# A token recurrence computed in three chunks of 12 tokens with sums over lags, in place of 64 scans

## Chip, cores and metric

The kernel runs on 1 core of one Trainium2 chip. The metric is the device time of one execution in microseconds; the time before is the median of 3 runs.

## What is computed

A vision tower: patch tokens, a recurrent attention (wkv6) and a mixture of 8 experts, then a differential attention and a mixture of 32 experts. 32 images of 37 tokens, 256 channels. The change acts on the recurrence alone (16 heads of size 16):

```python
def _wkv6(r, k, v, w, u):
    wd = jnp.exp(-jnp.exp(w))
    rT, kT, vT, wT = (a.transpose(1, 0, 2, 3) for a in (r, k, v, wd))

    def step(S, ins):
        r_t, k_t, v_t, w_t = ins
        kv = jnp.einsum('bhi,bhj->bhij', k_t, v_t)
        y_t = jnp.einsum('bhi,bhij->bhj', r_t, S + u[None, :, :, None] * kv)
        return (w_t[..., None] * S + kv, y_t)
    S0 = jnp.zeros((r.shape[0], H, HS, HS), r.dtype)
    _, ys = jax.lax.scan(step, S0, (rT, kT, vT, wT))
    return ys.transpose(1, 0, 2, 3)
```

## The kernel before

The kernel is a sequence of phases; a barrier of all engines stands between two phases, so no phase overlaps the next but for transfers started ahead. Channels lie on partitions (2 halves of 128, each 8 heads of 16), tokens of all images in a row along the free axis (4 streams of 8 images, 296 tokens each). `phase_tokens` embeds, normalises, mixes and projects, and leaves r, k, the decay w, and v as two parts (hi, lo); it also puts the u term (the bonus) into y. `phase_scan` then takes each of the 16 value columns of a head in turn, for each of 4 spans of 592 tokens: TensorE repeats the column of v over the head's 16 rows, VectorE multiplies by k and runs the scan over time, GpSimd multiplies the state by r, and TensorE sums over the head's rows into PSUM; VectorE adds that to y after 16 columns. Buffers are four deep, so the four engines work on different columns at once. The next phase starts with the normalisation of y.

Of the kernel before, what the change touches and what calls it, by code (L numbers as in the profile page):

```python
# [14 lines left out]
F32 = mybir.dt.float32  # L15
# [6 lines left out]
P = 128  # L22
# [203 lines left out]
def phase_tokens(nc, c):  # L226
    with ExitStack() as ctx:
# [15 lines left out]
        vf = [sb(f"vf{s}", [P, KH, CH]) for s in S2]  # L243
# [5 lines left out]
        head_ones = sb("head_ones", [P, P])  # L249
# [12 lines left out]
        v_hi_done, v_lo_done = sem("v_hi_done"), sem("v_lo_done")  # L262
# [7 lines left out]
        with nc.Block() as block:  # L270
            @block.sync
            def _(sp):
# [9 lines left out]
                for dst, src in ((w_lora[:, :, :], d["w_lora"]),  # L282
                                 (w_lora2[:, :], d["w_lora2"]), (w_rkv[:, :, :, :], d["w_rkv"]),
                                 (w_decay[:, :, :], d["w_decay"]), (w_decay2[:, :], d["w_decay2"]),
                                 (head_ones[:, :], d["head_ones"])):
                    sp.dma_start(dst, src).then_inc(consts_loaded, 16)
# [9 lines left out]
                sp.dma_start(c.red[:, :, :], d["red"]).then_inc(c.scan_tables_loaded, 16)  # L296
# [8 lines left out]
            def _(pe):  # L305
# [74 lines left out]
                for s in S2:  # L380
                    pe.wait_ge(ruk_ready, n[s])
                    for m in range(KH):
                        last = pe.matmul(c.ps[s][:, m, 0:CH], head_ones[:, :], mixed[s][:, m, :], start=True, stop=True)
                    last.then_inc(bonus_mm, 1)

            @block.vector
            def _(dve):
# [67 lines left out]
                for s in S2:  # L455
                    dve.wait_ge(bonus_mm, n[s])
                    dve.wait_ge(v_lo_done, n[s])
                    dve.wait_ge(decay_done, n[s])
                    dve.tensor_tensor(c.y[:, :, at[s]], c.ps[s][:, :, 0:CH], vf[s][:, :, :],
                                      ALU.mult).then_inc(bonus_done, 1)  # L460

            @block.scalar
            def _(act):
# [21 lines left out]
                for f, dst in ((1, c.k), (2, None), (3, c.r)):  # L485
                    for s in S2:
                        act.wait_ge(proj_ready, f * STREAMS + s + 1)
                        out = vf[s][:, :, :] if dst is None else dst[:, :, at[s]]
                        if f == 2:

                            act.activation(c.hi[:, :, at[s]], c.ps[s][:, :, 0:CH], ACT.Copy).then_inc(v_hi_done, 1)
                        act.activation(out, c.ps[s][:, :, 0:CH], ACT.Copy).then_inc(evacuated, 1)

            @block.gpsimd
            def _(pool):
# [13 lines left out]
                for s in S2:  # L509
                    pool.wait_ge(evacuated, 2 * STREAMS + s + 1)  # L510
                    pool.wait_ge(v_hi_done, s + 1)
                    pool.tensor_tensor(c.lo[:, :, at[s]], vf[s][:, :, :],
                                       c.hi[:, :, at[s]].bitcast(F32), ALU.subtract).then_inc(v_lo_done, 1)
# [4 lines left out]
def phase_scan(nc, c):  # L518
# [3 lines left out]
    SPAN = 2 * CH  # L522
    BANKS = 3
    KV_FREE = 4
    SLOTS = 4
    with ExitStack() as ctx:
        sb = lambda name, shape, dt=F32: ctx.enter_context(nc.sbuf_tensor(name, shape, dt))
        sem = c.sem
        kv = [sb(f"kv{b}", [P, SPAN]) for b in range(SLOTS)]
        state = [sb(f"state{b}", [P, SPAN]) for b in range(SLOTS)]  # L530
        rs = [sb(f"rs{b}", [P, SPAN]) for b in range(SLOTS)]
        sel = sb("sel_r", [P, HS, P], F32R)
        pv = [ctx.enter_context(nc.psum_tensor(f"pv{b}", [P, 2, 512], F32)) for b in range(BANKS)]
        py = ctx.enter_context(nc.psum_tensor("py", [P, 2, 512], F32))
        v_out, kv_ready, scanned, rs_ready, summed, y_done = (
            sem("v_out"), sem("kv_ready"), sem("scanned"), sem("rs_ready"), sem("summed"), sem("y_done"))
        sel_ready, w_zeroed = sem("sel_ready"), sem("w_zeroed")
        flat = lambda t: t[:, :, :].rearrange("p k n -> p (k n)")
        HALVES = KH * TOK // SPAN
        bank = lambda j: 1 if j == HS - 1 else j % BANKS  # L540

        def halves(eng, body):

            body(0, True, False)
            with eng.Fori(0, HALVES - 2) as it:
                body(it + 1, False, False)
            body(HALVES - 1, False, True)

        with nc.Block() as block:
            @block.tensor  # L550
            def _(pe):
                pe.wait_ge(sel_ready, 16)
                pe.wait_ge(c.scan_tables_loaded, 16)

                def repeat_v(i, j):

                    held = max([x for x in range(j) if bank(x) == bank(j)] or
                               [x - HS for x in range(HS) if bank(x) == bank(j)])
                    pe.wait_ge(kv_ready, i * HS + (held + 1 + KV_FREE))
                    for q in range(2):  # L560
                        for a, part in enumerate((c.hi, c.lo)):
                            at = i * SPAN + q * CH
                            last = pe.matmul(pv[bank(j)][:, q, 0:CH], sel[:, j, :],
                                             flat(part)[:, at:at + CH] if isinstance(at, int) else flat(part)[:, bass.ds(at, CH)],
                                             start=(a == 0), stop=(a == 1))
                    last.then_inc(v_out, 1)

                def reduce_rows(i, j):
                    pe.wait_ge(rs_ready, i * HS + (j + 1 + SLOTS))
                    if j == 0:  # L570
                        pe.wait_ge(y_done, i + 1)
                    for q in range(2):
                        last = pe.matmul(py[:, q, 0:CH], c.red[:, j, :], rs[j % SLOTS][:, q * CH:(q + 1) * CH],  # L573
                                         start=(j == 0), stop=(j == HS - 1))
                    last.then_inc(summed, 1)

                def body(i, first, last):

                    for j in range(HS):
                        if j + 2 < HS:  # L580
                            repeat_v(i, j + 2)
                        elif not last:
                            repeat_v(i + 1, j + 2 - HS)
                        if j > 0:
                            reduce_rows(i, j - 1)
                        elif not first:
                            reduce_rows(i - 1, HS - 1)
                    if last:
                        reduce_rows(i, HS - 1)

                repeat_v(0, 0)
                repeat_v(0, 1)
                halves(pe, body)

            @block.vector
            def _(dve):
                dve.sem_inc(kv_ready, KV_FREE)
                dve.sem_inc(y_done, 1)
                dve.sem_inc(summed, SLOTS)
                dve.memset(c.w[:, :, :].rearrange("p k (b t) -> p (k b) t", t=SEQ)[:, :, 0:1], 0.0).then_inc(w_zeroed, 1)  # L600
                dve.wait_ge(w_zeroed, 1)
                span = lambda t, i: (flat(t)[:, i * SPAN:(i + 1) * SPAN] if isinstance(i, int)
                                     else flat(t)[:, bass.ds(i * SPAN, SPAN)])
                by_bank = lambda ap: ap.rearrange("p (q n) -> p q n", q=2)

                def times_k(i, j):
                    dve.wait_ge(v_out, i * HS + (j + 1))
                    dve.tensor_tensor(by_bank(kv[j % SLOTS][:, :]), pv[bank(j)][:, :, 0:CH], by_bank(span(c.k, i)),
                                      ALU.mult).then_inc(kv_ready, 1)

                def take_y(i):
                    dve.wait_ge(summed, i * HS + (HS + SLOTS))
                    dve.tensor_tensor(by_bank(span(c.y, i)), py[:, :, 0:CH], by_bank(span(c.y, i)), ALU.add).then_inc(y_done, 1)

                def body(i, first, last):
                    for j in range(HS):
                        if j + 1 < HS:
                            times_k(i, j + 1)
                        elif not last:
                            times_k(i + 1, 0)  # L620
                        dve.wait_ge(kv_ready, i * HS + (j + 1 + KV_FREE))
                        dve.wait_ge(rs_ready, i * HS + (j + 1))
                        dve.tensor_tensor_scan(state[j % SLOTS][:, :], span(c.w, i), kv[j % SLOTS][:, :], 0.0,  # L623
                                               op0=ALU.mult, op1=ALU.add).then_inc(scanned, 1)
                        if j == 1 and not first:
                            take_y(i - 1)
                    if last:
                        take_y(i)

                times_k(0, 0)  # L630
                halves(dve, body)

            @block.gpsimd
            def _(pool):

                pool.dma_start(sel[:, :, :], c.dram["sel"]).then_inc(sel_ready, 16)

# [1426 lines left out]
```

## Time and profile before

| | before |
|---|---|
| time, median of 3 runs | 1182.86 us (1178.73 to 1185.69) |
| profiled execution: time, span | 1186.35 us, 1184.6 us |
| TensorE matmul busy over the span | 1019.3 us (86%) |
| VectorE busy | 657.3 us (55%) |
| ScalarE busy | 276.8 us (23%) |
| GpSimd busy | 355.5 us (30%) |
| VectorE busy in 150 to 200 us | 48.56 of 50 us |
| TensorE matmul busy in 150 to 200 us | 35.23 of 50 us, granted clock 0.97 |

Busy times are sums over stages with different limits; the last two rows are of a stretch inside the recurrence. The recurrence is the stretch between two barriers whose first and last instructions are among the rows below.

### The profile page before, as it was taken

The page shows a single profiled execution, that of the slowest core. Times are in us where ns is not written, and L with a number is a line of the kernel's source. Part 1 is how long each engine was busy: PE and PEld are TensorE (multiplying, and loading weights), DVE is VectorE, ACT ScalarE, POOL GpSimd, SP SyncE. Part 2 cuts the span into 40 slices and gives each one's busy share as a digit, 9 for nine tenths or more (in the row PEclk, how much of TensorE's full clock was granted, in tenths as well). Part 3 has the DMA queues.
Part 4 walks back from the last instruction along what each step waited for, and adds up shares of the span by engine and source line. Part 5 has one row for each costly group of instructions (what it writes and reads, how often), then busy time and mean ns, then how long its engine had stood idle before and what let it go on. Part 6 is the DMA issues. An engine that isn't in the chain of part 4 may idle for free. (4 is left out here: it accounts for less than half of the span.)

```text
span 1184.6 us, 15969 instructions
## 1 busy us (share of the span) xinstructions
PE 1019.3 (86%) x6027; PEld 900.9 (76%) x6027; DVE 657.3 (55%) x963; ACT 276.8 (23%) x456; POOL 355.5 (30%) x267
## 2 busy tenths in 40 slices
PE   8999576767795999999699678597599999999997
PEld 6756455555574999999587567586599999999997
DVE  1733699999657112111130699714567676767664
ACT  0332000000111211111043455311232333233321
POOL 0034544444202354544200144503113132323220
PEclk9789799998875999999789898778699999999999
DMA  8000100000006999998300000100332324242411
GB/s 290 6 1 1 36 1 0 1 0 1 24 1 237 341 328 326 331 324 271 62 1 1 1 1 0 55 1 1 115 107 96 122 80 135 68 135 67 135 41 41
DMA packets 23046, 111.99 MB, mean 95 GB/s; under 512 B 4534, under 2 KB 12406, under 8 KB 17112
## 3 DMA queue, kind: packets, MB, share of 16 engines
q0 software_dynamic: 8880, 62.40, 15.5%
q1 hardware_dynamic: 14120, 48.96, 12.3%
q8 instruction: 32, 0.52, 0.2%
q14 instruction: 14, 0.11, 0.0%
HBM read 103.81 MB, written 7.53 MB: 94 GB/s over the span
## 5 line engine op out<-in xcount | busy, mean ns | idle before, releaser
L573 PE MATMUL py<-rs,red 128*128 128x296 f32 x256 | 88.6, 474 | 52.3 <-POOL rs L648 43.4
L623 DVE TENSOR_TENSOR_SCAN state<-w,kv 128x592 f32<-128x592 f32 x64 | 123.1, 1925 | 0.0
L1479 PE MATMUL moe_pu<-hi,moe_whi 128*128 128x392 f32 (+1 forms) x408 | 107.5, 345 | 4.7 <-DVE moe_wlo L1537 4.7
L648 POOL TENSOR_TENSOR rs<-state,r 128x576 f32<-128x576 f32 x64 | 79.4, 1242 | 98.4 <-PE py L573 67.3
L1479 PE MATMUL moe_pu<-hi,moe_wlo 128*128 128x392 f32 (+1 forms) x408 | 107.1, 344 | 0.0
L1479 PE MATMUL moe_pu<-lo,moe_whi 128*128 128x392 f32 (+1 forms) x408 | 107.0, 344 | 0.0
L573 PEld LDWEIGHTS py<-rs,red 128*128 128x128 f32 x256 | 48.7, 210 | 75.2 <-POOL rs L648 56.0
L1302 DVE TENSOR_SCALAR moe_yb<-moe_ps,row_gates 128x256 f32<-128x256 f32 x26 | 12.6, 483 | 160.7 <-PE moe_ps L1225 160.7
L1213 PE MATMUL moe_ps<-moe_xt,moe_wt_area 128*128 128x128 f32 x832 | 99.0, 278 | 0.0
L1213 PEld LDWEIGHTS moe_ps<-moe_xt,moe_wt_area 128*128 128x128 f32 x832 | 97.0, 195 | 0.1
L1225 PE MATMUL moe_ps<-moe_wt_area,moe_hid 128*128 128x256 f32 x416 | 93.9, 379 | 0.0
L1445 POOL CAST moe_whi<-raw 128x1536 fp32r<-128x1536 f32 x16 | 23.5, 1469 | 232.2 <-PE moe_pd L1492 212.2
L1559 DVE TENSOR_TENSOR moe_hlo<-moe_hid,moe_hhi 128x784 fp32r<-128x784 f32 (+1 forms) x51 | 65.2, 1279 | 47.4 <-ACT moe_hhi L1529 47.4
L1553 DVE TENSOR_TENSOR moe_act_out<-moe_pu,moe_act_out 128x392 f32<-128x392 f32 (+1 forms) x102 | 57.4, 564 | 53.3 <-PE moe_pu L1479 52.9
L1225 PEld LDWEIGHTS moe_ps<-moe_wt_area,moe_hid 128*128 128x128 f32 x416 | 77.1, 190 | 9.4
L1479 PEld LDWEIGHTS moe_pu<-hi,moe_whi 128*128 128x128 f32 x408 | 75.7, 190 | 5.0 <-DVE moe_wlo L1537 5.0
L1479 PEld LDWEIGHTS moe_pu<-hi,moe_wlo 128*128 128x128 f32 x408 | 75.8, 190 | 0.0
L1479 PEld LDWEIGHTS moe_pu<-lo,moe_whi 128*128 128x128 f32 x408 | 75.7, 189 | 0.0
L1527 ACT ACTIVATE moe_act_out<-moe_pu 128x392 f32<-128x392 f32 (+1 forms) x102 | 50.8, 500 | 98.6 <-PE moe_pu L1479 98.4
L1529 ACT ACTIVATE moe_hhi<-moe_hid 128x784 fp32r<-128x784 f32 (+1 forms) x51 | 44.0, 863 | 127.7 <-DVE moe_hid L1557 127.7
L1447 POOL TENSOR_TENSOR moe_wlo<-raw,moe_whi 128x1536 fp32r<-128x1536 f32 x16 | 65.5, 4093 | 1.3
L1352 ACT ACTIVATE moe_hid<-moe_ps 128x512 f32<-128x512 f32 x52 | 31.1, 597 | 146.7 <-PE moe_ps L1213 146.6
(306 smaller groups left out, 1922.7 us busy)
## 6 DMA issues: line engine op xcount, KB each, us to landing
moe_spread<-gate_rows SPq DMA_DIRECT2D x17, 1184.0 KB, 6.5
raw<-in_moe SPq DMA_DIRECT2D x17, 768.0 KB, 7.7
x_rows<-raw SPq DMA_DIRECT2D x5, 256.0 KB, 2.2
moe_wt_area<-sums SPq DMA_DIRECT2D x5, 256.0 KB, 5.1
red<-in_red SPq DMA_DIRECT2D x1, 1024.0 KB, 10.0
sel_r<-in_sel POOLq DMA_DIRECT2D x1, 1024.0 KB, 5.4
raw<-in_wqkv SPq DMA_DIRECT2D x1, 1024.0 KB, 5.3
r<-in_patches SPq DMA_DIRECT2D x2, 432.0 KB, 4.9
```

The source lines that it names most:

```text
L573: last = pe.matmul(py[:, q, 0:CH], c.red[:, j, :], rs[j % SLOTS][:, q * CH:(q + 1) * CH], start=(j == 0), stop=(j == HS - 1))
L623: dve.tensor_tensor_scan(state[j % SLOTS][:, :], span(c.w, i), kv[j % SLOTS][:, :], 0.0, op0=ALU.mult, op1=ALU.add).then_inc(scanned, 1)
L648: pool.tensor_tensor(im(rs[j % SLOTS])[:, :, 1:SEQ], im(state[j % SLOTS])[:, :, 0:SEQ - 1], rv[:, :, 1:SEQ], ALU.mult).then_inc(rs_ready, 1)
L1213: last = pe.matmul(pu[b % 2][j // 4][:, j % 4, :], up_at(wt[b % WB], k, j), xt[b % 2][:, k, :], start=(k == 0), stop=(k == KH - 1))
L1225: last = pe.matmul(pd[b % 2][:, 0:C], hid[b % 2][:, j, :], down_at(wt[b % WB], j), start=(j == 0), stop=(j == UP - 1))
L1352: act.activation(hid[b % 2][:, 4 * q:4 * q + 4, :], pu[b % 2][q][:, :, :], ACT.Silu).then_inc(hid_ready, 1)
L1447: pool.tensor_tensor(wlo[b][:, :], raw[b][:, 0:WIDTH], whi[b][:, :].bitcast(F32), ALU.subtract).then_inc(split_done, 1)
L1479: last = pe.matmul(pu[j][:, 0:w], up_at(wt[b], k, j), xt[:, k, at], start=(n == 0), stop=(n == 5))
L1527: act.activation(o[:, j, 0:w], pu[bank][:, 0:w], ACT.Silu).then_inc(act_done, 1)
L1529: act.activation(hhi[q][:, :, 0:w], hid[q][:, :, 0:w], ACT.Copy).then_inc(hi_ready, 1)
L1553: dve.tensor_tensor(act_out[q][:, a, 0:w], pu[2 * a + 1][:, 0:w], act_out[q][:, a, 0:w], ALU.mult).then_inc(multiplied, 1)
L1559: dve.tensor_tensor(hlo[q][:, :, 0:w], hid[q][:, :, 0:w], hhi[q][:, :, 0:w].bitcast(F32), ALU.subtract).then_inc(hid_split, 1)
```

## The change

The 37 tokens are one start token and three chunks of 12. Inside a chunk the output is a sum over lags d = 1 to 11: r times the decays carried between the two tokens times k, summed over the head's channels by a matmul with a block matrix of ones, times v, added to y. The first chunk also takes a term from token 0. Between chunks the state is an outer product of decayed keys and values (keys and values turned by TensorE transposes, ScalarE copies them out), masked to the diagonal blocks of the heads (VectorE for odd batches, ScalarE for even ones, one operation per head) and applied to the faded r by a matmul. The pieces of the lag sums and the 32 batches of states are interleaved by `due`. v stays whole in `c.v`: the two-part split on ScalarE and GpSimd, the tables `sel` and `red` and their loads go, and a small `head_mask` is loaded. GpSimd has only two memsets left in this phase.

```diff
@@ phase_tokens
-                for f, dst in ((1, c.k), (2, None), (3, c.r)):
+                for f, dst in ((1, c.k), (2, c.v), (3, c.r)):
                     for s in S2:
                         act.wait_ge(proj_ready, f * STREAMS + s + 1)
-                        out = vf[s][:, :, :] if dst is None else dst[:, :, at[s]]
-                        if f == 2:
-                            act.activation(c.hi[:, :, at[s]], c.ps[s][:, :, 0:CH], ACT.Copy).then_inc(v_hi_done, 1)
-                        act.activation(out, c.ps[s][:, :, 0:CH], ACT.Copy).then_inc(evacuated, 1)
+                        act.activation(dst[:, :, at[s]], c.ps[s][:, :, 0:CH], ACT.Copy).then_inc(evacuated, 1)
...
-                for s in S2:
-                    pool.wait_ge(evacuated, 2 * STREAMS + s + 1)
-                    pool.wait_ge(v_hi_done, s + 1)
-                    pool.tensor_tensor(c.lo[:, :, at[s]], vf[s][:, :, :],
-                                       c.hi[:, :, at[s]].bitcast(F32), ALU.subtract).then_inc(v_lo_done, 1)
@@ phase_scan is removed, phase_wkv takes its place
+def phase_wkv(nc, c):
+    LEN, CHUNKS_T = 12, 3
+    ROWS = KH * IMAGES
+    HALF = ROWS // 2
+    BLK = 32
+    GROUPS = HALF // 4
+    BATCHES = 2 * GROUPS * 2
+    APPLY_LAG = 3
+    EARLY = 6
+    YGROUP = 8
+    QB, AB, ZB = 3, 2, 2
+    MBUF = 6
+    HEADS_P = P // HS
     with ExitStack() as ctx:
+        sb = lambda name, shape, dt=F32: ctx.enter_context(nc.sbuf_tensor(f"wkv_{name}", shape, dt))
+        sem = lambda name: c.sem(f"wkv_{name}")
+        by_row = lambda t: t[:, :, :].rearrange("p k (b t) -> p (k b) t", t=SEQ)
+        r, k, w, v, y = (by_row(t) for t in (c.r, c.k, c.w, c.v, c.y))
+        carried = sb("carried", [P, ROWS, CHUNKS_T, LEN])
+        reach = sb("reach", [P, ROWS, CHUNKS_T, LEN])
+        left = sb("left", [P, ROWS, 2, LEN])
+        whole = sb("whole", [P, ROWS, 2])
+        faded = sb("faded", [P, ROWS, CHUNKS_T, LEN])
+        keys = [sb(f"keys{i}", [P, ROWS, BLK]) for i in range(2)]
+        v_pad = keys[1]
+        keys_t = [sb(f"keys_t{i}", [P, GROUPS, C]) for i in range(2)]
+        v_t = sb("v_t", [P, GROUPS, C])
+        q = [sb(f"q{i}", [P, CHUNKS_T * HALF * (LEN - 2)]) for i in range(QB)]
+        z = [sb(f"z{i}", [P, CHUNKS_T * HALF * (LEN - 2)]) for i in range(ZB)]
+        state = [sb(f"state{i}", [P, 4, P]) for i in range(MBUF)]
+        pa = [ctx.enter_context(nc.psum_tensor(f"wkv_pa{i}", [P, 1024], F32)) for i in range(AB)]
+        po = [ctx.enter_context(nc.psum_tensor(f"wkv_po{i}", [P, 512], F32)) for i in range(2)]
+        pys = [ctx.enter_context(nc.psum_tensor(f"wkv_py{i}", [P, 512], F32)) for i in range(2)]
+        padded, left_step, reach_step, keys_step, keys_ready, faded_ready = (
+            sem("padded"), sem("left_step"), sem("reach_step"), sem("keys_step"), sem("keys_ready"), sem("faded_ready"))
+        q_ready, summed, z_ready, y_added, r_carried = sem("q_ready"), sem("summed"), sem("z_ready"), sem("y_added"), sem("r_carried")
+        v_copied = sem("v_copied")
+        masked_act, masked_dve = sem("masked_act"), sem("masked_dve")
+        turned, turned_done, outer_out, applied, state_added = (
+            sem("turned"), sem("turned_done"), sem("outer_out"), sem("applied"), sem("state_added"))
+        def spans(t, rows, cs, first, length):
+            return t[:, rows, 1:1 + CHUNKS_T * LEN].rearrange("p r (c x) -> p c r x", x=LEN)[:, cs, :, first:first + length]
+        both = [slice(0, HALF), slice(HALF, ROWS)]
+        pieces = [(1, both[h], slice(i, i + 1)) for i in range(CHUNKS_T) for h in range(2)]
+        pieces += [(d, both[h], slice(0, CHUNKS_T)) for d in range(2, LEN) for h in range(2)]
+        pieces += [(LEN, slice(0, ROWS), slice(0, 1))]
+        NP = len(pieces)
+        size = lambda n: (pieces[n][2].stop - pieces[n][2].start) * (pieces[n][1].stop - pieces[n][1].start) * width(n)
+        width = lambda n: LEN - pieces[n][0] if pieces[n][0] < LEN else LEN
+        def view(t, n):
+            d, rows, cs = pieces[n]
+            return t[:, 0:size(n)].rearrange("p (c r x) -> p c r x", c=cs.stop - cs.start, x=width(n))
+        due = lambda slot: EARLY + (slot + 1) * (NP - EARLY) // (BATCHES + APPLY_LAG)
+        state_after = [due(YGROUP * (i + 1) - 1 + APPLY_LAG) for i in range(BATCHES // YGROUP)]
+        def batch(i):
+            group, rest = divmod(i, YGROUP)
+            bound, b = divmod(rest, 4)
+            return group // 2, [group % 2 * 4 + j for j in range(4)], bound, b
         with nc.Block() as block:
             @block.tensor
             def _(pe):
                 pe.wait_ge(c.scan_tables_loaded, 16)
+                def turn(n):
+                    if n < GROUPS:
+                        g, source = n, v_pad
+                        pe.wait_ge(v_copied, 1)
+                    else:
+                        g, source = (n - GROUPS) // 2, keys[(n - GROUPS) % 2]
+                        pe.wait_ge(keys_ready, 1)
+                    if n >= 4:
+                        pe.wait_ge(turned_done, n // 2 - 1)
+                    for half in range(2):
+                        last = pe.transpose(po[n // 2 % 2][:, (n % 2) * C + half * P:(n % 2) * C + (half + 1) * P],
+                                            source[:, half * HALF + 4 * g:half * HALF + 4 * g + 4, :].rearrange("p r x -> p (r x)"), c.ident_p[:, :])
+                    if n % 2:
+                        last.then_inc(turned, 1)
+                def wait_masked(i):
+                    if i % 2:
+                        pe.wait_ge(masked_dve, i // 2 + 1)
+                    else:
+                        pe.wait_ge(masked_act, (i // 2 + 1) * HEADS_P)
+                def outer(i):
+                    half, gs, bound, b = batch(i)
+                    pe.wait_ge(turned_done, 3 * GROUPS // 2 - (i == 0))
+                    if i >= 2:
+                        wait_masked(i - 2)
+                    rows = slice(BLK * b, BLK * b + (LEN + 1, 2 * LEN + 1)[bound])
+                    for j, g in enumerate(gs):
+                        last = pe.matmul(po[i % 2][:, j * P:(j + 1) * P], keys_t[bound][rows, g, half * P:(half + 1) * P],
+                                         v_t[rows, g, half * P:(half + 1) * P], start=True, stop=True)
+                    last.then_inc(outer_out, 1)
+                def apply(i):
+                    half, gs, bound, b = batch(i)
+                    group = i // YGROUP
+                    pe.wait_ge(faded_ready, 1)
+                    wait_masked(i)
+                    if i % YGROUP == 0 and group >= 2:
+                        pe.wait_ge(state_added, group - 1)
+                    for j, g in enumerate(gs):
+                        at = (j * 4 + b) * 2 * LEN + bound * LEN
+                        last = pe.matmul(pys[group % 2][:, at:at + LEN], state[i % MBUF][:, j, :],
+                                         faded[:, half * HALF + 4 * g + b, bound + 1, :], start=True, stop=True)
+                    last.then_inc(applied, 1)
+                def head_sums(n):
+                    pe.wait_ge(q_ready, n + 1)
+                    if n >= AB:
+                        pe.wait_ge(z_ready, n - AB + 1)
+                    for at in range(0, size(n), 512):
+                        end = min(size(n), at + 512)
+                        last = pe.matmul(pa[n % AB][:, at:end], c.head_ones[:, :], q[n % QB][:, at:end], start=True, stop=True)
                     last.then_inc(summed, 1)
+                for n in range(GROUPS):
+                    turn(n)
+                head_sums(0)
+                head_sums(1)
+                done = 2
+                for n in range(GROUPS, 3 * GROUPS):
+                    turn(n)
+                    if n % 4 == 3:
+                        head_sums(done)
+                        done += 1
+                for slot in range(BATCHES + APPLY_LAG):
+                    if slot < BATCHES:
+                        outer(slot)
+                    if slot >= APPLY_LAG:
+                        apply(slot - APPLY_LAG)
+                    while done < due(slot):
+                        head_sums(done)
+                        done += 1
             @block.vector
             def _(dve):
+                steps = LEN - 1
+                def leave(p):
+                    if p == LEN - 1:
+                        dve.memset(left[:, :, :, p], 1.0).then_inc(left_step, 1)
+                        return
+                    dve.wait_ge(left_step, LEN - 1 - p)
+                    dve.tensor_tensor(left[:, :, :, p], left[:, :, :, p + 1],
+                                      w[:, :, 2 + p:2 + p + LEN + 1:LEN], ALU.mult).then_inc(left_step, 1)
+                def arrive(p):
+                    if p == 0:
+                        dve.memset(reach[:, :, :, 0], 1.0).then_inc(reach_step, 1)
+                        return
+                    dve.wait_ge(reach_step, p)
+                    dve.tensor_tensor(reach[:, :, :, p], reach[:, :, :, p - 1],
+                                      w[:, :, p:p + 2 * LEN + 1:LEN], ALU.mult).then_inc(reach_step, 1)
+                def multiply(n):
+                    d, rows, cs = pieces[n]
+                    if n >= QB:
+                        dve.wait_ge(summed, n - QB + 1)
+                    if d == 1:
+                        source = spans(r, rows, cs, 1, LEN - 1)
+                    elif d < LEN:
+                        dve.wait_ge(r_carried, 2 * (d - 2) + (n % 2) + 1)
+                        source = carried[:, rows, cs, d:LEN].rearrange("p r c x -> p c r x")
+                    else:
+                        dve.wait_ge(faded_ready, 1)
+                        source = faded[:, :, 0, :].unsqueeze(1)
+                    other = spans(k, rows, cs, 0, LEN - d) if d < LEN else \
+                        k[:, :, 0:1].to_broadcast([P, ROWS, LEN]).unsqueeze(1)
+                    dve.tensor_tensor(view(q[n % QB], n), source, other, ALU.mult).then_inc(q_ready, 1)
+                def carry(d, h):
+                    rows = both[h]
+                    if d == 1:
+                        source = spans(r, rows, slice(0, CHUNKS_T), 2, LEN - 2)
+                    else:
+                        dve.wait_ge(r_carried, 2 * (d - 2) + h + 1)
+                        source = carried[:, rows, :, d + 1:LEN].rearrange("p r c x -> p c r x")
+                    dve.tensor_tensor(carried[:, rows, :, d + 1:LEN].rearrange("p r c x -> p c r x"), source,
+                                      spans(w, rows, slice(0, CHUNKS_T), 1, LEN - d - 1), ALU.mult).then_inc(r_carried, 1)
+                def times_v(n):
+                    d, rows, cs = pieces[n]
+                    dve.wait_ge(summed, n + 1)
+                    if n >= ZB:
+                        dve.wait_ge(y_added, n - ZB + 1)
+                    other = spans(v, rows, cs, 0, LEN - d) if d < LEN else \
+                        v[:, :, 0:1].to_broadcast([P, ROWS, LEN]).unsqueeze(1)
+                    dve.tensor_tensor(view(z[n % ZB], n), view(pa[n % AB], n), other, ALU.mult).then_inc(z_ready, 1)
+                def add_y(n):
+                    d, rows, cs = pieces[n]
+                    dve.wait_ge(z_ready, n + 1)
+                    if n:
+                        dve.wait_ge(y_added, n)
+                    target = spans(y, rows, cs, d, LEN - d) if d < LEN else y[:, :, 1:1 + LEN].unsqueeze(1)
+                    dve.tensor_tensor(target, view(z[n % ZB], n), target, ALU.add).then_inc(y_added, 1)
+                def mask(i):
+                    dve.wait_ge(outer_out, i + 1)
+                    if i >= MBUF:
+                        dve.wait_ge(applied, i - MBUF + 1)
+                    dve.tensor_tensor(state[i % MBUF][:, :, :], po[i % 2][:, :].rearrange("p (b n) -> p b n", n=P),
+                                      over_halves(c.head_ones[:, :], 4), ALU.mult).then_inc(masked_dve, 1)
+                def add_state(i, n):
+                    dve.wait_ge(applied, YGROUP * (i + 1))
+                    dve.wait_ge(y_added, n)
+                    target = y[:, 16 * i:16 * (i + 1), 1 + LEN:SEQ]
+                    dve.tensor_tensor(target, pys[i % 2][:, 0:16 * 2 * LEN].rearrange("p (r x) -> p r x", x=2 * LEN), target,
+                                      ALU.add).then_inc(state_added, 1)
+                    dve.wait_ge(state_added, i + 1)
+                for p in range(LEN):
+                    leave(LEN - 1 - p)
+                    arrive(p)
+                    if p in (2, 5, 8):
+                        multiply(p // 3)
+                dve.wait_ge(left_step, LEN)
+                dve.tensor_tensor(whole[:, :, :], left[:, :, :, 0], w[:, :, 1:LEN + 2:LEN], ALU.mult).then_inc(keys_step, 1)
+                dve.wait_ge(padded, 1)
+                dve.wait_ge(turned, GROUPS // 2)
+                dve.tensor_tensor(keys[0][:, :, 1:LEN + 1], k[:, :, 1:LEN + 1], left[:, :, 0, :], ALU.mult).then_inc(keys_step, 1)
+                dve.tensor_tensor(keys[1][:, :, LEN + 1:2 * LEN + 1], k[:, :, LEN + 1:2 * LEN + 1], left[:, :, 1, :],
+                                  ALU.mult).then_inc(keys_step, 1)
+                dve.wait_ge(keys_step, 1)
+                dve.tensor_tensor(keys[0][:, :, 0], k[:, :, 0], whole[:, :, 0], ALU.mult).then_inc(keys_step, 1)
+                dve.wait_ge(padded, 2)
+                dve.wait_ge(keys_step, 4)
+                dve.tensor_tensor(keys[1][:, :, 0:LEN + 1], keys[0][:, :, 0:LEN + 1],
+                                  whole[:, :, 1:2].to_broadcast([P, ROWS, LEN + 1]), ALU.mult).then_inc(keys_ready, 1)
+                dve.wait_ge(reach_step, LEN)
+                dve.tensor_tensor(faded[:, :, :, :].rearrange("p r c x -> p r (c x)"), r[:, :, 1:SEQ],
+                                  reach[:, :, :, :].rearrange("p r c x -> p r (c x)"), ALU.mult).then_inc(faded_ready, 1)
+                for h in range(2):
+                    carry(1, h)
+                for n in range(NP):
+                    d, rows, cs = pieces[n]
+                    if n + QB < NP:
+                        multiply(n + QB)
+                    times_v(n)
+                    if 1 < pieces[min(n + QB, NP - 1)][0] < LEN - 1:
+                        dve.wait_ge(q_ready, n + QB + 1)
+                        carry(pieces[n + QB][0], (n + QB) % 2)
+                    if n:
+                        add_y(n - 1)
+                    for i in range(1, BATCHES, 2):
+                        if due(i - 1) == n:
+                            mask(i)
+                    for i in range(len(state_after)):
+                        if state_after[i] == n and n < NP - 1:
+                            add_state(i, n)
+                add_y(NP - 1)
+                for i in range(len(state_after)):
+                    if state_after[i] >= NP - 1:
+                        add_state(i, NP)
+                dve.wait_ge(y_added, NP)
+            @block.scalar
+            def _(act):
+                act.activation(v_pad[:, :, :], v[:, :, 0:BLK], ACT.Copy).then_inc(v_copied, 1)
+                for pair in range(3 * GROUPS // 2):
+                    act.wait_ge(turned, pair + 1)
+                    for n in (2 * pair, 2 * pair + 1):
+                        target = v_t[:, n, :] if n < GROUPS else keys_t[(n - GROUPS) % 2][:, (n - GROUPS) // 2, :]
+                        last = act.activation(target, po[pair % 2][:, (n % 2) * C:(n % 2 + 1) * C], ACT.Copy)
+                    last.then_inc(turned_done, 1)
+                for i in range(0, BATCHES, 2):
+                    act.wait_ge(outer_out, i + 1)
+                    if i >= MBUF:
+                        act.wait_ge(applied, i - MBUF + 1)
+                    for head in range(HEADS_P):
+                        cols = slice(head * HS, (head + 1) * HS)
+                        act.activation(state[i % MBUF][:, :, cols], po[i % 2][:, :].rearrange("p (b n) -> p b n", n=P)[:, :, cols],
+                                       ACT.Copy, scale=c.head_mask[:, head:head + 1]).then_inc(masked_act, 1)
             @block.gpsimd
             def _(pool):
+                pool.memset(keys[0][:, :, LEN + 1:BLK], 0.0).then_inc(padded, 1)
+                pool.wait_ge(turned, GROUPS // 2)
+                pool.memset(keys[1][:, :, 2 * LEN + 1:BLK], 0.0).then_inc(padded, 1)
```

## Rows read from the trace of the kernel before

**Rows 1.** Timeline at both ends of the recurrence: start, length (us), engine, instruction.

```profile
118.31 6.52 POOL L512 TENSOR_TENSOR lo<-vf,hi 128x592 fp32r<-128x592 f32 x4
...
130.17 0.11 DVE L600 MEMSET w<- 128x64 f32 x1 [1.42 <-PEq L1949]
...
315.36 0.12 DVE L1250 MEMSET moe_take<- 128x80 f32 x1 [0.82 <-PEq L1949]
```

**Rows 2.** Groups by form, 130 to 420 us, VectorE: xcount | busy us, mean ns | idle.

```profile
L623 DVE TENSOR_TENSOR_SCAN state<-w,kv 128x592 f32<-128x592 f32 x64 | 123.1, 1925 | 0.0
...
L608 DVE TENSOR_TENSOR kv<-pv,k 128x592 f32<-128x592 f32 x64 | 47.9, 748 | 14.8 <-PE pv L563 14.7
...
L160 DVE RECIPROCAL moe_std<-moe_std 74x4 f32<-74x4 f32 x8 | 1.4, 171 | 5.2 <-ACT moe_std L155 5.2
```

**Rows 3.** The same view, TensorE.

```profile
L573 PE MATMUL py<-rs,red 128*128 128x296 f32 x256 | 88.6, 474 | 52.3 <-POOL rs L648 43.4 <-DVE y L613 8.9
...
L1213 PE MATMUL moe_ps<-moe_xt,moe_wt_area 128*128 128x128 f32 x186 | 23.6, 289 | 0.0
```

More of the change, by code:

```diff
@@ L242, in phase_tokens @@
         tanh_d = [sb(f"tanh_d{s}", [64, CH]) for s in S2]
-        vf = [sb(f"vf{s}", [P, KH, CH]) for s in S2]
         w_lora = sb("w_lora", [P, KH, P])
@@ L248, in phase_tokens @@
         w_decay2 = sb("w_decay2", [64, C])
-        head_ones = sb("head_ones", [P, P])
         sem = c.sem
@@ L261, in phase_tokens @@
         decay1_ready, decay_tanh, decay_done = sem("decay1_ready"), sem("decay_tanh"), sem("decay_done")
-        v_hi_done, v_lo_done = sem("v_hi_done"), sem("v_lo_done")
         ruk_ready, bonus_mm, bonus_done = sem("ruk_ready"), sem("bonus_mm"), sem("bonus_done")
@@ L284, in _ @@
                                  (w_decay[:, :, :], d["w_decay"]), (w_decay2[:, :], d["w_decay2"]),
-                                 (head_ones[:, :], d["head_ones"])):
+                                 (c.head_ones[:, :], d["head_ones"])):
                     sp.dma_start(dst, src).then_inc(consts_loaded, 16)
@@ L295, in _ @@
                     sp.dma_start(dst, src).then_inc(c.late_loaded, 16)
-                sp.dma_start(c.red[:, :, :], d["red"]).then_inc(c.scan_tables_loaded, 16)
+                sp.dma_start(c.head_mask[:, :], d["head_mask"]).then_inc(c.scan_tables_loaded, 16)
                 sp.wait_ge(zero_ready, 1)
@@ L382, in _ @@
                     for m in range(KH):
-                        last = pe.matmul(c.ps[s][:, m, 0:CH], head_ones[:, :], mixed[s][:, m, :], start=True, stop=True)
+                        last = pe.matmul(c.ps[s][:, m, 0:CH], c.head_ones[:, :], mixed[s][:, m, :], start=True, stop=True)
                     last.then_inc(bonus_mm, 1)
@@ L456, in _ @@
                     dve.wait_ge(bonus_mm, n[s])
-                    dve.wait_ge(v_lo_done, n[s])
+                    dve.wait_ge(evacuated, 2 * STREAMS + s + 1)
                     dve.wait_ge(decay_done, n[s])
-                    dve.tensor_tensor(c.y[:, :, at[s]], c.ps[s][:, :, 0:CH], vf[s][:, :, :],
+                    dve.tensor_tensor(c.y[:, :, at[s]], c.ps[s][:, :, 0:CH], c.v[:, :, at[s]],
                                       ALU.mult).then_inc(bonus_done, 1)
@@ L508, in _ @@
                         pool.tensor_tensor(xf[s][:, :, :], mixed[s][:, :, :], xn[s][:, :, :], ALU.add).then_inc(xf_ready, 1)
-                for s in S2:
-                    pool.wait_ge(evacuated, 2 * STREAMS + s + 1)
-                    pool.wait_ge(v_hi_done, s + 1)
-                    pool.tensor_tensor(c.lo[:, :, at[s]], vf[s][:, :, :],
-                                       c.hi[:, :, at[s]].bitcast(F32), ALU.subtract).then_inc(v_lo_done, 1)
[L518 to L525, printed above, removed]
-    with ExitStack() as ctx:
[L527 to L547, printed above, removed]
@@ L551, in _ @@
             def _(pe):
-                pe.wait_ge(sel_ready, 16)
                 pe.wait_ge(c.scan_tables_loaded, 16)
[L555 to L574, printed above, removed]
-                    last.then_inc(summed, 1)
[L577 to L589, printed above, removed]
@@ L591, in _ @@
-                repeat_v(0, 0)
-                repeat_v(0, 1)
-                halves(pe, body)
+                def turn(n):
[12 more added lines that the diff above has]
+                        last.then_inc(turned, 1)
@@ L595, in _ @@
             @block.vector
             def _(dve):
[L597 to L628, printed above, removed]
@@ L630, in _ @@
-                times_k(0, 0)
-                halves(dve, body)
+                steps = LEN - 1
[6 more added lines that the diff above has]
+                                      w[:, :, 2 + p:2 + p + LEN + 1:LEN], ALU.mult).then_inc(left_step, 1)
@@ L633, in _ @@
             @block.gpsimd
             def _(pool):
-                pool.dma_start(sel[:, :, :], c.dram["sel"]).then_inc(sel_ready, 16)
-                for b in range(SLOTS):
-                    pool.memset(rs[b][:, :], 0.0).then_inc(rs_ready, 1)
-                pool.wait_ge(rs_ready, SLOTS)
-                with pool.Fori(0, HALVES) as i:
-                    for j in range(HS):
-                        pool.wait_ge(scanned, i * HS + j + 1)
-                        wait_alone(c, pool, summed, i * HS + j + 1)
-                        im = lambda t: t[:, :].rearrange("p (b t) -> p b t", t=SEQ)
-                        rv = flat(c.r)[:, bass.ds(i * SPAN, SPAN)].rearrange("p (b t) -> p b t", t=SEQ)
-                        pool.tensor_tensor(im(rs[j % SLOTS])[:, :, 1:SEQ], im(state[j % SLOTS])[:, :, 0:SEQ - 1], rv[:, :, 1:SEQ],
-                                           ALU.mult).then_inc(rs_ready, 1)
+                pool.memset(keys[0][:, :, LEN + 1:BLK], 0.0).then_inc(padded, 1)
@@ L1954, in tower @@
             c.r, c.k, c.w = (rb(name, [P, KH, TOK]) for name in ("r", "k", "w"))
-            c.red = rb("red", [P, HS, P])
+            c.v, c.head_ones, c.head_mask = rb("v", [P, KH, TOK]), rb("head_ones", [P, P]), rb("head_mask", [P, P // HS])
             phase(phase_tokens)
-            phase(phase_scan)
+            phase(phase_wkv)
         with ExitStack() as attention:
@@ L2015 @@
     put["head_ones"] = (row[:, None] // HS == row[None, :] // HS).astype(f)
-    same = row[:, None, None] // HS == row[None, None, :] // HS
-    j = np.arange(HS)[None, :, None]
-    put["sel"] = (same & (row[:, None, None] % HS == j)).astype(f)
-    put["red"] = (same & (row[None, None, :] % HS == j)).astype(f)
+    put["head_mask"] = (row[:, None] // HS == np.arange(P // HS)[None, :]).astype(f)
     put["router0"] = rows(a["L0_ffn_router_w"].T)
```

## The prediction

> The change rewrites one phase, the recurrence, which runs alone between two barriers from 130.2 to 315.4 us: 185.2 us [rows 1]. VectorE bounds it: the scans had no idle time ahead of them, and scans (123.1), products with k (47.9) and the idle time before those (14.8) sum to 185.8 us [rows 2]. So the phase's length comes off the end one for one; nothing else overlaps it.
>
> What replaces it. A VectorE operation costs 171 ns on 4 elements and 748 ns on 592, so about 167 ns plus 0.98 ns per element [rows 2]. Per partition I count 69,000 elements in about 150 operations: three passes over the lags (3 x 13,440), carried decays (10,560), masks (8,192), decay products, keys, faded queries and state sums (9,920). That is 67.6 + 25.2 = 93 us.
>
> TensorE gets 13,440 columns of head sums (0.346 us per 296: 16 us), 128 outer products, 128 applications and 48 transposes at no more than 0.127 us each (39 us): 55 us [rows 3]. ScalarE's masks are 128 small operations, beside the rest. TensorE mostly hides, but not wholly: outer product i+2 needs the mask of i, which VectorE makes behind a lag's adds, and in most slots the next head sums stand behind that outer product. I count some 13 such round trips at 1 to 1.5 us, 15 us, and 5 us for the turned keys at the start and the last states at the end. New phase: 113 us, 72 us less. In the phase ahead GpSimd's 6.5 us of splitting v go [rows 1]; VectorE worked beside them, and I estimate 2 us.
>
> Sum: 1182.9 - 74 = 1109 us. The range covers a phase of 92 to 141 us.
>
> The strongest way to a slower kernel: VectorE and TensorE take strict turns with TensorE at half speed, 93 + 110 = 203 us for the phase, 1199 us in all.
>
> Predicted 1109 us, range 1088 to 1137; faster by over 0.5% 0.95, within 0.5% 0.02, slower 0.03.

## The result and the profile after

The kernel with the change takes 1211.38 us (median of 4 runs, 1209.97 to 1212.08) against 1183.65 us before: ratio 1.0239, 95% interval 1.0205 to 1.0273. It is slower by 28 us where 74 us less were forecast.

The timeline at the two ends of the recurrence answers to [rows 1]: the phase ran from 130.4 to 342.5 us, 212 us in place of 185. It begins when it began before.

```profile
130.35 0.17 DVE L664 MEMSET wkv_left<- 128x128 f32 x1 [1.20 <-PEq L2108]
...
342.53 0.12 DVE L1409 MEMSET moe_take<- 128x80 f32 x1 [1.10 <-PEq L2108]
```

Busy time of each engine (TensorE's matmuls, its weight loads, VectorE, ScalarE, GpSimd; count of records in brackets), then TensorE's granted clock, DMA share and GB/s: the whole phase with the change, then the phase before.

```profile
130.20:342.50 212.30, 174.56 (x637) 138.33 (x637) 87.90 (x151) 37.68 (x153) 1.55 (x2) 0.55 0.00 1
```
```profile
130.20:315.30 185.10, 125.75 (x512) 94.01 (x513) 164.69 (x133) 0.00 (x0) 82.38 (x69) 0.91 0.02 6
```

VectorE went from 164.7 to 87.9 us, as the change set out to do and as forecast (93). TensorE went from 125.8 to 174.6 us, and its clock from 0.91 to 0.55. The bound has moved: VectorE idles for 124 us of the phase, TensorE for 38.

The groups by form of the changed kernel, 120 to 380 us, stand where [rows 2] and [rows 3] stood:

```profile
L625 PE MATMUL wkv_py<-wkv_faded,wkv_state 128*128 128x12 f32 x256 | 59.8, 369 | 0.0
...
L612 PE MATMUL wkv_po<-wkv_v_t,wkv_keys_t 25*128 25x128 f32 x128 | 33.1, 436 | 6.0 <-DVE wkv_state L729 6.0
L612 PE MATMUL wkv_po<-wkv_v_t,wkv_keys_t 13*128 13x128 f32 x128 | 29.6, 406 | 16.7 <-DVE wkv_state L729 16.7
...
L729 DVE TENSOR_TENSOR wkv_state<-wkv_po,head_ones 128x512 f32<-128x512 f32 x16 | 10.9, 683 | 0.0
```

The source issues 128 outer products and 128 applications; the trace holds 256 records of each. A float32 matmul is two records here. [rows 3] said so already: the sums over rows before are 16 x 4 x 2 = 128 matmuls in the source and 256 records. The states cost TensorE 59.8 + 62.7 = 122.5 us.

Who waited for whom in the phase (us in total, times, longest):

```profile
DVE wkv_q L694 <- PE wkv_pa L635: 93.5, 16, 10.6
...
PE wkv_po L612 <- DVE wkv_state L729: 22.6, 7, 4.7
...
DVE wkv_z L714 <- PE wkv_pa L635: 12.4, 3, 6.0
```

One round trip in order of time (start, length):

```profile
202.57 2.91 PE L635 MATMUL wkv_pa<-wkv_q,head_ones 128*128 128x512 f32 x4
...
205.52 0.86 DVE L694 TENSOR_TENSOR wkv_q<-wkv_carried,k 128x672 f32<-128x672 f32 x1 [10.60 <-PE wkv_pa L635]
206.30 0.95 DVE L714 TENSOR_TENSOR wkv_z<-wkv_pa,v 128x768 f32<-128x768 f32 x1
207.16 0.75 DVE L704 TENSOR_TENSOR wkv_carried<-wkv_carried,w 128x576 f32<-128x576 f32 x1
207.83 1.05 DVE L722 TENSOR_TENSOR y<-wkv_z,y 128x864 f32<-128x864 f32 x1
208.80 0.68 DVE L729 TENSOR_TENSOR wkv_state<-wkv_po,head_ones 128x512 f32<-128x512 f32 x1
...
209.63 2.04 PE L612 MATMUL wkv_po<-wkv_v_t,wkv_keys_t 13*128 13x128 f32 x8 [4.14 <-DVE wkv_state L729]
...
211.59 1.88 PE L625 MATMUL wkv_py<-wkv_faded,wkv_state 128*128 128x12 f32 x8
```

VectorE waits 10.6 us for head sums that stand behind outer products and applications; then TensorE waits 4.1 us until VectorE has done four operations of the lag sums and the mask. A batch takes TensorE 2.04 us for the outer products and 1.88 for the applications.

The clock, and the busy share beside it, with the change (busy as above):

```profile
160.00:180.00 20.00, 15.32 (x49) 10.28 (x48) 10.31 (x14) 3.50 (x16) 0.00 (x0) 0.61 0.00 1
180.00:200.00 20.00, 15.76 (x58) 12.93 (x58) 7.82 (x9) 1.75 (x8) 0.00 (x0) 0.50 0.00 0
...
220.00:240.00 20.00, 19.97 (x73) 16.30 (x72) 7.29 (x11) 3.31 (x17) 0.00 (x0) 0.50 0.00 0
```

From 220 to 240 us TensorE is busy all the time and its clock is at the lower of its two levels, 1.2 GHz. Before, in the scan, it was busy 35.23 of 50 us at 0.97. Two things can thus have made the phase long: the waits between the engines, and the clock; and the first may cause the second. The experiments take them apart.

### The profile page after: what moved, and what is told of

Read it like the earlier page. It is cut to its first block and busy times, and to the rows that moved or that the text cites. A ratio compares the mean times of both kernels' runs of the same rounds, so it can differ in the third digit from the quotient of the medians.

```text
span 1209.2 us, 16213 instructions
## 1 busy us (share of the span) xinstructions
PE 1069.2 (88%) x6151; PEld 946.0 (78%) x6151; DVE 577.7 (48%) x981; ACT 312.2 (26%) x605; POOL 268.9 (22%) x196
## 5 line engine op out<-in xcount | busy, mean ns | idle before, releaser
L1256 POOL DMA_INDIRECT moe_wt_area<-in_blocks,weight_rows x26 | 25.7, 989 | 264.7 <-DVE weight_rows L1113 257.1
L612 PEld LDWEIGHTS wkv_po<-wkv_v_t,wkv_keys_t 13*128 13x128 f32 (+1 forms) x256 | 54.0, 310 | 37.4 <-issue 36.4
L612 PE MATMUL wkv_po<-wkv_v_t,wkv_keys_t 13*128 13x128 f32 (+1 forms) x256 | 62.7, 421 | 22.7 <-DVE wkv_state L729 22.6
L694 DVE TENSOR_TENSOR wkv_q<-wkv_carried,k 128x960 f32<-128x960 f32 (+9 forms) x20 | 14.3, 715 | 105.4 <-PE wkv_pa L635 93.1
```

The lines of the kernel that those rows point to most:

```text
L612: last = pe.matmul(po[i % 2][:, j * P:(j + 1) * P], keys_t[bound][rows, g, half * P:(half + 1) * P], v_t[rows, g, half * P:(half + 1) * P] ...
L1256: pool.indirect_dma_start(wt[b % WB][:, :], None, c.dram["blocks0"][:, :], bass.IndirectOffsetOnAxis(ap=c.weight_rows[:, b:b + 1], axis=0) ...
```

## The experiments

**The chunk states left out.**

```diff
-                    if slot < BATCHES:
-                        outer(slot)
-                    if slot >= APPLY_LAG:
-                        apply(slot - APPLY_LAG)
...
-                        if due(i - 1) == n:
-                            mask(i)
...
```

ScalarE's masks and `add_state` are gone as well.

> Leaves out the outer products, their masks, their application and the sum of the states into y: the part of the recurrence that crosses chunks isn't computed. The lag sums, the decays, the turned keys stay. Theory A (TensorE's own time in the states bounds the phase): the states' matmuls are busy 122 us in the changed kernel's trace, so the phase of 212 us falls to what VectorE needs for the rest, 80 to 100 us, and the kernel to 1080 to 1105 us. Theory B (the chain between VectorE and TensorE of the lag sums is what is long): less than half of that goes, and the kernel stays over 1150 us.

Measured: 1082.86 us, one run; the phase takes 80.5 us (127.2 to 207.7). The windows of this run:

```profile
160.00:180.00 20.00, 11.46 (x24) 4.91 (x24) 20.00 (x25) 0.00 (x0) 0.00 (x0) 0.83 0.00 1
180.00:200.00 20.00, 15.90 (x26) 6.37 (x26) 20.00 (x42) 0.00 (x0) 0.00 (x0) 0.56 0.00 0
```

VectorE is busy without a gap, though the clock falls to 0.56: the lag sums alone are bound by VectorE. The states bring 128.5 of the kernel's us, so theory A holds against theory B. It doesn't yet say whether by their own time or by the order in which they stand.

**The outer products over all 128 rows.**

```diff
-                    rows = slice(BLK * b, BLK * b + (LEN + 1, 2 * LEN + 1)[bound])
+                    rows = slice(0, P)
```

> The outer products run over all 128 rows of the turned keys and values in place of 13 or 25 of them: the same instructions, the same columns, the same waits, more of the array in use. The states then sum over four images at once, so what is computed across chunks is another thing. Theory A1 (the granted clock lies at 0.50 because of the shape of this phase's matmuls): the clock between 160 us and the end of the phase rises well over 0.5 (0.75 or more), a batch of four outer products takes 1.0 to 1.1 us in place of 2.0, and the kernel falls by 40 to 90 us, to 1120 to 1170 us. Theory B1 (the clock is low because TensorE stands still for 4 to 5 us at the masks of VectorE): clock 0.50 as in the changed kernel, 1211 us within 5.

Measured: 1174.32 us, one run, 37 us less with the same instructions. The clock of the whole phase is 0.66 (it was 0.55):

```profile
180.00:200.00 20.00, 11.61 (x52) 8.87 (x51) 8.78 (x11) 3.49 (x16) 0.00 (x0) 0.70 0.00 0
...
260.00:280.00 20.00, 17.97 (x117) 16.19 (x118) 7.65 (x18) 5.89 (x28) 0.00 (x0) 0.84 0.00 0
280.00:300.00 20.00, 18.25 (x83) 17.77 (x84) 5.88 (x14) 2.83 (x14) 0.00 (x0) 0.50 0.00 1
```

The shape matters, so theory B1 falls as it was put; but the clock rose less than theory A1 had it, the time lies 4 us above its range, and 25.8 us of waits for masks stayed. A batch of outer products takes 2.05 us where the clock is low, as with 13 or 25 rows (2.04 to 2.07), and 1.05 to 1.14 where it is high. The Trainium skill, "TensorE: Matmul & The Clock Gate", section "LDWEIGHTS (loading the stationary operand)", says that the rows of a weight load don't set its time, its columns do; these batches agree.

**Head sums one piece earlier on TensorE.**

```diff
-                    while done < due(slot):
+                    while done < min(NP, due(slot) + 1):
```

> TensorE makes the head sums of each lag piece one piece earlier in its order, so that VectorE's next piece no longer waits for an outer product that itself waits for VectorE's mask; the work is the same. Theory A (TensorE's time at the granted clock of 0.5 bounds the phase): TensorE was idle in 24 of the 180 us from 160 to 340, so at most 24 us go, the clock stays about 0.5, and the kernel takes 1187 to 1211 us. Theory B (the round trips between the engines, and the low clock that the idle stretches bring, make the phase long): the clock rises over 0.7 and 50 us or more go, to 1160 us or less.

Measured: 1185.75 us (10 runs, 1176.7 to 1188.47), ratio to before 1.0004, interval 0.9981 to 1.0027; 25.6 us less than the change; the phase takes 188.9 us (127.4 to 316.3), 23.3 less. Theory A: 24 us of idle time was there to be had, and about that went, 1 us more than its range allows. TensorE is now busy in every microsecond from 180 to 300 us, and the clock has not moved:

```profile
180.00:200.00 20.00, 20.00 (x71) 15.68 (x70) 7.26 (x11) 3.49 (x16) 0.00 (x0) 0.50 0.00 1
200.00:220.00 20.00, 20.00 (x73) 16.31 (x73) 8.31 (x13) 3.49 (x16) 0.00 (x0) 0.50 0.00 0
220.00:240.00 20.00, 20.00 (x70) 15.60 (x70) 6.63 (x12) 3.49 (x16) 0.00 (x0) 0.50 0.00 1
```

So the idle stretches are not what holds the clock at 0.50; the round trips that this order avoids cost 25.6 us. The fall itself did come with a wait: from 155 to 160 us the clock was 1.00, TensorE then stood 2.1 us at a mask, and from 165 us on it was 0.50.

**Both edits together.** As in the second run, what crosses chunks is a sum over four images.

> Head sums one piece earlier and outer products over all 128 rows together (the states sum over four images, so what crosses chunks is another thing). With the earlier head sums alone TensorE was busy without a gap at a granted clock of 0.50; with the full rows alone the clock was 0.50 to 0.84 and TensorE still waited 25.8 us for masks. Theory A2 (the clock is held down by the shape of the matmuls and by standing still at the masks, both; at the full clock TensorE needs half of its time): clock 0.9 or more from 165 us on, a batch of outer products 1.0 us, the phase 105 to 135 us in place of 186, the kernel 1105 to 1138 us. Theory B2 (the clock is held at 0.5 to 0.75 by something that neither edit touches, such as the applications with 12 columns): clock under 0.8, the kernel 1145 us or more.

Measured: 1118.26 us, one run; the phase takes 112.4 us (135.6 to 248.0). Its start lies 8 us later than with the earlier head sums alone, though the phase ahead is the same in both; there the granted clock from 60 to 80 us was 0.59 in place of 1.00.

```profile
180.00:200.00 20.00, 20.00 (x155) 17.98 (x154) 18.21 (x26) 6.98 (x32) 0.00 (x0) 1.00 0.00 1
200.00:220.00 20.00, 20.00 (x151) 17.67 (x151) 14.06 (x27) 6.98 (x32) 0.00 (x0) 1.00 0.00 1
220.00:240.00 20.00, 20.00 (x176) 19.79 (x174) 10.82 (x26) 8.72 (x40) 0.00 (x0) 1.00 0.01 2
```

The whole phase, here and with the earlier head sums alone:

```profile
135.60:248.00 112.40, 96.37 (x637) 82.77 (x637) 88.07 (x151) 37.55 (x153) 1.43 (x2) 0.87 0.00 1
```
```profile
127.40:316.30 188.90, 173.05 (x637) 138.27 (x637) 88.61 (x151) 37.49 (x153) 1.37 (x2) 0.55 0.00 1
```

The states' matmuls in this run:

```profile
L612 PE MATMUL wkv_po<-wkv_v_t,wkv_keys_t 128*128 128x128 f32 x256 | 35.5, 282 | 2.5 <-DVE wkv_state L729 2.5
...
L625 PE MATMUL wkv_py<-wkv_faded,wkv_state 128*128 128x12 f32 x256 | 31.4, 252 | 0.0
```

Two kernels with TensorE equally full, equal in the number of instructions and in columns, differ by the rows of 256 records alone (how many they are, and with that at which row they start): 0.50 against 1.00 from 180 to 240 us, and 67.5 us of the kernel's time; the phase itself loses 76.5. Theory A2 holds, and TensorE's work falls from 173.1 to 96.4 us busy.

**Head sums earlier, and every batch of outer products made twice.** The first time over all 128 rows, then as the change has it, into the same place; the result is the change's.

```diff
+                    for j, g in enumerate(gs):
+                        pe.matmul(po[i % 2][:, j * P:(j + 1) * P], keys_t[bound][:, g, half * P:(half + 1) * P],
+                                  v_t[:, g, half * P:(half + 1) * P], start=True, stop=True)
                     for j, g in enumerate(gs):
                         last = pe.matmul(po[i % 2][:, j * P:(j + 1) * P], keys_t[bound][rows, g, half * P:(half + 1) * P],
```

> Head sums one piece earlier, and ahead of each batch's four outer products the same four once more over all 128 rows into the same place, which the real ones then overwrite: the result is that of the change, and TensorE has 128 more float32 matmuls to do. At a granted clock of 0.50 these would cost 32 x 2.0 = 64 us on a TensorE that is never idle: 1250 us. Theory A2 (the narrow outer products hold the clock down): the clock rises to 0.85 or more, 32 batches cost 1.0 us more each but all of TensorE's work halves, and the kernel gets faster than the 1186 us with the earlier head sums alone, 1135 to 1170 us. Theory B2 (the clock doesn't depend on this): clock about 0.5 and 1235 to 1255 us.

Measured: 1184.21 us, one run. Neither forecast: the 128 additional matmuls cost nothing beyond the spread of the ten runs with the earlier head sums (1176.7 to 1188.47, median 1185.75), where at 0.50 they would have cost 64 us. The clock was up for the first part of the states and down for the last:

```profile
160.00:180.00 20.00, 20.00 (x131) 16.26 (x131) 17.86 (x22) 3.85 (x18) 0.00 (x0) 1.00 0.00 1
...
220.00:240.00 20.00, 20.00 (x108) 16.49 (x108) 7.03 (x15) 3.50 (x16) 0.00 (x0) 0.74 0.00 0
...
260.00:280.00 20.00, 20.00 (x83) 18.14 (x82) 2.96 (x8) 3.50 (x16) 0.00 (x0) 0.50 0.00 1
```

With the data and the result of the change the clock answers to full-row matmuls as well; it did not stay up: in the last part of the states, where the head sums are shorter, it was at 0.50 again, though TensorE was busy all the time, and the extra matmuls took back there what they had won before. What the clock lacked there stays open.

## Why the prediction was wrong

**The main cause.** The phase ended bound by TensorE, not by VectorE as forecast: TensorE was busy 174.6 of the phase's 212 us, at a mean granted clock of 0.55, while VectorE was busy for 88. The clock is the larger part. With TensorE's order mended so that it never stood idle from 180 to 300 us, the kernel took 1185.75 us at a clock of 0.50; with the outer products then made over 128 rows in place of 13 or 25, the same instructions and columns, the clock from 180 to 240 us was 1.00 and the kernel took 1118.26 us (one run). It is the clock that costs, and not the row count by itself: four outer products of 13 rows took 2.07 us at the low level and 1.15 at the full one, four over 128 rows 2.05 and 1.05 to 1.14. The low clock thus cost 67.5 us and the round trips between VectorE and TensorE 25.6 us (1211.4 to 1185.75): together 93 of the 102 us by which the time missed its forecast. Read from the phase alone they are 76.5 and 23.3 us, as the part ahead of the phase happened to run 8 us longer in that one run; the phase went from 212.2 to 188.9 and to 112.4 us. In the other order the shares differ (the full rows alone took 37 us off, the better order after that 56), since idle time and narrow matmuls hold the clock down together.

**The agreement of 112.4 with the 113 us forecast is luck.** The forecast was 93 us of VectorE's work and 20 us of round trips, with TensorE hidden. In the run that took 112.4 us the round trips had been shortened, and TensorE, busy for 96.4 us, had no idle time from 180 to 240 us while VectorE's busy share fell from 18.2 to 10.8 of 20 us. So at the better clock, too, TensorE bounded the later part of the phase.

**VectorE's work: right.** About 93 us had been worked out from a price of 167 ns plus 0.98 ns per element; the trace has 87.9. With the chunk states left out the phase takes 80.5 us, with VectorE at 20.00 of 20 us from 160 to 200.

**TensorE's work: the step that failed.** It had been put at 55 us, and hidden behind VectorE; it measured 174.6 us and set the phase's length. Two factors were missed.

- The price per record was taken as the price per matmul. A float32 matmul leaves two records: the 128 outer products appear as 256, and so do the 128 row sums of the kernel before, whose source line showed it. (The 48 transposes are one record each.) With the outer products over all rows and the better order, at a mean clock of 0.87, the phase's TensorE work is 96.4 us busy, not 55; that alone is more than VectorE's 88. The Trainium skill, "FP8 and Floating Point Precision", section "TensorE Precision Notes", has a true float32 product go through the array four times. The head sums agree: in that run, at a clock of 1.00, those of 768 and of 672 columns took 1.54 and 1.38 us, so 96 columns took 0.16 us, by my estimate from these two four clocks of 2.4 GHz each.
- The clock of the kernel before was carried over. There TensorE was busy 35 of 50 us at 0.97 with matmuls of 296 columns over 128 rows. The new matmuls, 13 or 25 rows deep or 12 columns wide, ran, beside head sums of 128 rows, at 0.50 even where TensorE had no idle time for 120 us. With the better order alone TensorE's work was still 173.1 us; the rows of the outer products make the step from there to 96.4.

**The round trips: right in kind, a little small.** Some 13 of them at 1 to 1.5 us and 5 us at the ends had been counted, 20 us in all, added to VectorE's work. What counted was the idle time of TensorE, 38 us of the phase. Having TensorE make its head sums one piece earlier, ahead of the outer product that waits for VectorE's mask, took 25.6 us off and left 16 us of that idle time.

**The token phase: the 2 us were there, and can't be seen in the total.** They had been allowed for GpSimd's split of v, beside which VectorE works. From ScalarE's last copy of r to the start of the recurrence it took 8.3 us before (121.84 to 130.17) and 6.0 with the change (124.38 to 130.35). VectorE's eight operations there (shortest, median and longest in ns; before, then with the change) had a median of 1.69 us beside the split and of 0.52 without it:

```profile
L452 DVE SCALAR_TENSOR_TENSOR mixed<-r,vec,k x8: 514/1692/1702, 116.5 to 125.5; 128x296 f32<-128x296 f32 x8
```
```profile
L449 DVE SCALAR_TENSOR_TENSOR mixed<-r,vec,k x8: 514/520/1702, 119.1 to 125.5; 128x296 f32<-128x296 f32 x8
```

The recurrence still begins at the same time in both traces, since that last copy came 2.5 us later with the change; from 60 to 80 us the granted clock was 0.78 in place of 0.99. This part varies: in five further kernels, which leave it as the change has it, the recurrence began anywhere from 127.2 to 135.6 us.

**The slow case that had been named.** It was the right one in kind, both engines in turns with TensorE at half speed, and was given a chance of 3% and 1199 us. Half speed was thought of as an accident of that case; with this phase's matmuls the clock was at 0.50 for most of the phase. The measured 1211 us lies beyond it, as its TensorE term (110 us) came from the same miscount.

## What to carry to other kernels

Before a price is taken from a group of records, divide its count by the matmuls that the source issues; for float32 here it is two. When work moves to TensorE as many small matmuls, price it at both clock levels, and read in the trace which level such shapes get: a busy TensorE is not thereby a fast one. On an engine that works in order, put the work that nobody holds up ahead of the instruction that waits; here one line's change of order was worth 25.6 us.

## What was not expected of the hardware

With its head sums made one piece earlier, TensorE had no idle time from 180 to 300 us (by the profile, which models the ends of matmuls) and stayed at a granted clock of 0.50; the same instruction stream with outer products over 128 rows in place of 13 or 25 ran at 1.00 from 180 to 240 us. The Trainium skill, "TensorE: Matmul & The Clock Gate", section "What's actually happening", has the clock set by how busy the engine has lately been. By that the first of these streams would have run at the full clock, in about 112 us for the phase, as the second did; it took 189. The measurement decides: which rows the matmuls take counts here too. Whether it is their number or where among the 128 they start isn't told apart, as the edit changed both: the narrow ones start at row 0, 32, 64 or 96. How much is needed, and whether columns count, these runs don't tell either; the applications with 12 columns were not varied.

A further 128 float32 matmuls over all rows, on a TensorE that was never idle from 180 to 300 us, cost no time beyond the spread of runs (1184.21 us, one run, against a median of 1185.75), as the clock stood higher with them: 1.00 in place of 0.55 from 160 to 180 us, and 0.91 in place of 0.50 from 180 to 220.
